# Second batch's experts 1 to 14: second layer with features in rows, on rounded halves

## What was changed

For experts 1 to 14 of the second batch the second layer keeps features in rows: w2 as weights, the hidden chunk (512 tokens) as moving data, each split into a rounded high half and the rounded rest, in three products. ScalarE's gelu writes back to PSUM; ScalarE (three of four chunks from the ninth on, before that all) or VectorE rounds it into the high half, and VectorE subtracts for the low half. The gates are stored as rows in DRAM and spread over the partitions by DMA; VectorE multiplies the expert's output by them and adds into a sum with features in rows, which TensorE transposes at the end. GpSimd splits the 14 experts' w2 into freed SBUF, from expert 12 of the first batch on. Hardware loops become unrolled code, the first batch's last norm moves from VectorE and the middle of ScalarE's order to its end and to GpSimd, and some copies of elimination factors in ScalarE's early order stand elsewhere.

```diff
+        TURNED = E - 2
+        LAG = 3
+        def second_slot(u):
+            whole, raw = ((AkkR, Akk), (AkvR, Akv), (MR, Mf), (PtR, Pt))[(u - 1) // 4]
+            h = 2 * ((u - 1) % 4)
+            return whole[:, h, :], whole[:, h + 1, :], raw[:, h + 1, :]
+        def rounded_by_vector(m):
+            return m % FC == 0 and m >= 2 * FC
...
+                if u == 1:
+                    sp.wait_ge(s["gT_sb"], 2)
+                    sp.dma_start(gate_rows, gatesT).then_inc(s["ld_gates"], 16)
+                    sp.wait_ge(s["ld_gates"], 16)
+                if u <= TURNED:
+                    if u > 2:
+                        sp.wait_ge(s["gated"], u - 2)
+                    sp.dma_start(gate_bc[:, k, :], gate_rows[u:u + 1, :].broadcast_to((P, S))).then_inc(ld_gb[k], 16)
...
+            def turned_down(m):
+                u, c = 1 + m // FC, m % FC
+                pe.wait_ge(s["low_ready"], m + 1)
...
+                high, low = (w[:, c * P:(c + 1) * P] for w in second_slot(u)[0:2])
+                o = PS[:, y_bank(u), :]
+                mm(o, high, hidH[:, m % FC, :], start=(c == 0), stop=False)
+                mm(o, high, hidL[:, m % FC, :], start=False, stop=False)
+                inc(mm(o, low, hidH[:, m % FC, :], start=False, stop=(c == FC - 1)), "yT_ready")
+            def turned_sums():
+                pe.wait_ge(s["gated"], TURNED)
+                for t in range(TB):
+                    last = nc.tensor.transpose(PS[:, 2, t * P:(t + 1) * P], accT[:, t * P:(t + 1) * P], ident)
...
-            with pe.Fori(0, E - 2, 2) as r:
-                for u in (0, 1):
-                    for c in range(FC):
-                        up_chunk(1, u + 1, c, r)
-                        down_block(1, u, c, r)
+            for m in range(TURNED * FC):
+                up_chunk(1, 1 + m // FC, m % FC)
+                if m < FC:
+                    down_block(1, 0, m)
+                if m >= LAG:
+                    turned_down(m - LAG)
             for c in range(FC):
                 up_chunk(1, E - 1, c)
-                down_block(1, E - 2, c)
+                if c < LAG:
+                    turned_down(TURNED * FC - LAG + c)
+            turned_sums()
             for t in range(TB):
-                down_block(1, E - 1, t, bank=LAST_BANKS[t])
+                last_block(t)
...
+            def turned_gelu(m):
...
+                A(h, h, ACT.Gelu, bias=b1_sb[:, u % 2, c:c + 1]).then_inc(s["gelu_ready"], 1)
+                if not rounded_by_vector(m):
+                    act.wait_ge(s["gelu_ready"], n + 1)
+                    act.wait_ge(s["yT_ready"], m - LAG) if m > LAG else act.wait_ge(s["y_ready"], E)
+                    nc.scalar.copy(hidH[:, c, :], h).then_inc(s["high_ready"], 1)
...
+            def second_split(u):
+                pool.wait_ge(ld_w2s[(u - 1) // 2], 32)
+                high, low, raw = second_slot(u)
+                step(Gp.tensor_tensor(high.rearrange("p (c n) -> p c n", c=FC),
+                                      raw.rearrange("p (c n) -> p c n", c=FC), bc(onesq[:], 1, FC), ALU.mult))
+                step(Gp.tensor_tensor(low, raw, f(high), ALU.subtract), "w2s_ready")
...
+            def turned_halves(m):
+                h = PS[:, h_bank(1, FC + m), :]
+                if rounded_by_vector(m):
+                    dve.wait_ge(s["gelu_ready"], FC * E + FC + m + 1)
+                    dve.wait_ge(s["yT_ready"], m - LAG)
+                    step(V.tensor_copy(hidH[:, m % FC, :], h), "high_dve")
+                else:
+                    dve.wait_ge(s["high_ready"], high_count(m))
+                V.tensor_tensor(hidL[:, m % FC, :], h, f(hidH[:, m % FC, :]), ALU.subtract).then_inc(s["low_ready"], 1)
+            def gate_product(u):
...
+                V.tensor_tensor(accT if u == 1 else y, y, gate_bc[:, u % 2, :], ALU.mult).then_inc(
+                    s["gated" if u == 1 else "gate_product"], 1)
+            def gate_sum(u):
+                if u > 1:
...
+                    V.tensor_tensor(accT, accT, PS[:, y_bank(u), :], ALU.add).then_inc(s["gated"], 1)
+            for m in range(TURNED * FC):
+                u = (m - LAG + 1) // FC if (m - LAG + 1) % FC == 0 else 0
+                if u:
+                    gate_product(u)
+                turned_halves(m)
+                if u:
+                    gate_sum(u)
...
+            gate_product(TURNED)
+            gate_sum(TURNED)
+            dve.wait_ge(s["acc_done"], TB * (E + 1 - NKEPT))
+            dve.wait_ge(s["accT_ready"], 1)
+            tt(flat(acc[:, 1]), flat(acc[:, 1]), PS[:, 2, :], ALU.add)
```

More of the change, by code:

```diff
@@ L51, in bc, with decoder_layer, rounded @@
     return v.broadcast_to(tuple(shape))
-def decoder_layer(nc, xTok, xT, ctxT, wqkv, wsmall, gw2, wo, cols, rowsb, xw, keysrw, b2, w1T, w2T, b1T, consts, out):
+def decoder_layer(nc, xTok, xT, ctxT, wqkv, wsmall, gw2, wo, cols, rowsb, xw, keysrw, b2, w1T, w2T, b1T, consts, gate_rows, out):
     ctx = ExitStack()
     with ctx:
+        place = {}
+        def rounded(name, shape, at):
+            return nc.alloc_sbuf_tensor_at(name, shape, F32R, offset=place[at])
         def sb(name, shape, dt=F32):
+            place[name] = -(-nc.sbuf_base // 32) * 32
             return ctx.enter_context(nc.sbuf_tensor(name, shape, dt))
@@ L183, in decoder_layer @@
         fin = x_sb
+        mv0 = sb("mv0", [P, TB, 2])
+        rstd0 = sb("rstd0", [P, TB])
         scratch = Pt[:].rearrange("p r s -> p (r s)")
@@ L201, in decoder_layer @@
         vx_ready vx_sb rc_ready ks_ready v_ready cE_ready kxS_ready ws_ready gslot_ready
-        dve_chain act_chain pool_chain factors_ready factors_kept last_pivot last_rows solved_last second_factors second_kept h_ready gelu_ready y_ready y_sb last_y_ready kept_done acc_done out_done fin_ready"""
+        dve_chain act_chain pool_chain factors_ready factors_kept last_pivot last_rows solved_last second_factors second_kept w2s_ready high_ready high_dve low_ready yT_ready gate_product gated ld_gates accT_ready first_stats first_rstd first_rows h_ready gelu_ready y_ready y_sb last_y_ready kept_done acc_done out_done fin_ready"""
         s = {n: sem(n) for n in names.split()}
@@ L207, in decoder_layer @@
         wh_ready = [sem(f"wh_ready_{i}") for i in range(2)]
+        ld_gb = [sem(f"ld_gb_{i}") for i in range(2)]
+        ld_w2s = [sem(f"ld_w2s_{i}") for i in range(E // 2 - 1)]
         block = ctx.enter_context(nc.Block())
@@ L312, in decoder_layer, with high_count @@
         NKEPT = len(KEPT_Y)
+        TURNED = E - 2
+        LAG = 3
+        hidH = rounded("hidR", [P, 2, FC, S], "hid")[:, 1]
+        hidL = rounded("OsbR", [P, FC, S], "Osb")
+        AkkR, AkvR = rounded("AkkR", [P, DH, S], "Akk"), rounded("AkvR", [P, DH, S], "Akv")
+        MR, PtR = rounded("MR", [P, DH, S], "M"), rounded("PtR", [P, FC, S], "Pt")
+        Mf = M[:].rearrange("p i j g -> p (i j g)")[:, 0:DH * S].rearrange("p (h n) -> p h n", n=S)
+        gate_bc = gateT
+        accT = fgt[:]
+        def second_slot(u):
[4 more added lines that the diff above has]
+            return m % FC == 0 and m >= 2 * FC
+        def high_count(m):
+            return sum(not rounded_by_vector(i) for i in range(m + 1))
         OUT_ORDER = (0, 2, 4, 6, 1, 3, 5, 7)
@@ L345, in second_weights, with loop_weights @@
                 sp.dma_start(w2_sb[:, k, :, :], of(w2T, e, "c n")).then_inc(ld_w2[k], 16)
[L347 to L351, removed]
+            def loop_weights(i, k):
+                second_weights(k, sp.snap(i * 2 + k), sp.snap(i * 2 + (k - 1)), sp.snap(i * (2 * FC) + FC * (k - 1)))
+                first_weights(k, sp.snap(i * 2 + (k + 2)), sp.snap(i * 2 + (k + 1)))
             sp.wait_ge(s["rep_sb"], NK - KEPT)
@@ L362, in _ @@
                 sp.dma_start(w2_sb[:, k, :, :], w2T[k]).then_inc(ld_w2[k], 16)
-            with sp.Fori(1, E // 2 - 1) as i:
+            with sp.Fori(1, 4) as i:
                 for k in range(2):
[L365 to L376, removed]
+                    loop_weights(i, k)
+            for u in range(8, E):
+                second_weights(u % 2, u, u - 1, FC * (u - 1))
+                first_weights(u % 2, (u + 2) % E, u + 1)
+                if u == 9:
+                    sp.wait_ge(s["oT_ready"], 2 * DH)
+                elif u == E - 1:
+                    sp.wait_ge(s["pv_done"], 40)
+                if u >= 9:
+                    for e in (2 * u - 17, 2 * u - 16):
+                        sp.dma_start(second_slot(e)[2], w2T[e].rearrange("p c n -> p (c n)")).then_inc(ld_w2s[u - 9], 16)
@@ new lines, in _ @@
+            second_weights(0, 0, E - 1, FC * (E - 1))
+            first_weights(0, 2, E + 1)
+            for u in range(1, E):
+                k = u % 2
+                if u == E - 1:
+                    second_weights(k, u, E, FC * (E + u - 1))
+                else:
+                    sp.wait_ge(s["gelu_ready"], FC * (E + u - 1))
```

(135 more changed lines are left out.)

## What the kernel has to compute

```python
# x: (2, 512, 128); w1: (16, 512, 128); w2: (16, 128, 512)
w = softmax(top4(logits))                                  # gates, zero elsewhere
hidden = gelu(einsum('bld,efd->blef', x, w1) + b1)         # first layer
exp_out = einsum('blef,edf->bled', hidden, w2) + b2        # second layer
fused = sum over the chosen experts of w * exp_out
x = layernorm(x + fused)
```

## Baseline

| what | value |
|---|---|
| time, median of 3 runs | 396.1 us (395.26 to 396.51) |
| the profiled execution | 398.28 us, its span 396.5 us |
| busy in the span | PE 355.6 us (90%), DVE 259.4 (65%), ACT 212.0 (53%), POOL 128.3 (32%) |
| 340 to 360 us (second batch's experts) | PE 20.00 of 20 us, DVE 4.44, ACT 8.79, POOL 7.68, granted clock 1.00 |
| second layer, both batches (line 656) | 1024 records, PE busy 135.3 us |
| first layer (lines 642 to 644) | 126 records each, PE busy 160.5 us |
| gelu (line 961) | 128 of 688 ns, ACT busy 86.7 us |

### Its profile

How to read it: one execution, slowest core, us unless ns; L and a number is a source line. 1 busy time by engine, 2 the same in 40 slices (tenths; PEclk the granted TensorE clock), 3 DMA queues, 4 the chain that set the end, 5 groups by cost and what they waited for, 6 DMA issues and landing times.

```text
span 396.5 us, 6156 instructions
## 1 busy us (share of the span) xinstructions
PE 355.6 (90%) x1988; PEld 262.8 (66%) x1988; DVE 259.4 (65%) x536; ACT 212.0 (53%) x374; POOL 128.3 (32%) x146
## 2 busy tenths in 40 slices
PE   8996753877979789999999998899999999999995
PEld 4353121223534559999687995489888999999995
DVE  4699987877999889999787775644552131312215
ACT  2574549415357475555397337667755444444444
POOL 5910875700500013535222222022224252434400
PEclk9999555899999999999999999999899999999999
DMA  6000000000310001222211111011112232313120
GB/s 188 31 0 3 0 0 1 0 0 4 105 54 0 2 0 55 84 78 103 58 53 55 53 55 53 1 55 54 55 56 59 101 81 79 104 56 106 53 80 26
DMA packets 17126, 19.82 MB, mean 50 GB/s; under 512 B 6456, under 2 KB 8400, under 8 KB 17104
## 3 DMA queue, kind: packets, MB, share of 16 engines
q1 hardware_dynamic: 17104, 19.55, 16.1%
HBM read 19.01 MB, written 0.52 MB: 49 GB/s over the span
## 4 chain that ended last, share of the span: by engine, by line
PE 72%; DVE 14%; ACT 11%; issue 3%; ACTq 0%; DVEq 0%
PE PS L656 26%; PE PS L642 7%; PE PS L643 7%; PE PS L644 7%; PE PS L435 3%; PE PS L519 2%; PE PS L532 2%; DVE PS L1190 2%; DVE nmx L1402 2%; PE PS L498 2%; PE PS L486 2%; PE PS L525 2%; PE PS L668 1%; ACT Pt L918 1%; ACT hid L961 1%
## 5 line engine op out<-in xcount | busy, mean ns | idle before, releaser
L656 PEld LDWEIGHTS PS<-wrep,hid 128*128 128x128 f32 x1024 | 133.7, 192 | 12.8 <-issue 1.6
L961 ACT ACTIVATE hid<-PS,b_sb 128x512 f32<-128x512 f32 x128 | 86.7, 688 | 95.5 <-PE PS L644 95.2
L656 PE MATMUL PS<-wrep,hid 128*128 128x128 f32 x1024 | 135.3, 276 | 0.9 <-DVE x L1486 0.5
L1160 POOL TENSOR_TENSOR w1H<-wrep,onesq 128x512 fp32r<-128x512 f32 x32 | 41.5, 1296 | 212.6 <-PE PS L644 191.4
L642 PE MATMUL PS<-x2H,w1H 128*128 128x512 f32 x126 | 60.5, 480 | 0.2 <-ACT hid L961 0.2
L1486 DVE SCALAR_TENSOR_TENSOR x<-PS,gslot,x 128x128 f32<-128x128 f32 x56 | 15.8, 344 | 60.5 <-PE PS L656 60.5
L643 PE MATMUL PS<-x2L,w1H 128*128 128x512 f32 x126 | 50.1, 397 | 0.0
L644 PE MATMUL PS<-x2H,w1L 128*128 128x512 f32 x126 | 49.9, 396 | 0.0
L1162 POOL TENSOR_TENSOR w1L<-wrep,w1H 128x512 fp32r<-128x512 f32 x32 | 41.4, 1295 | 2.5
L435 PE MATMUL PS<-xT_sb,wrep 128*128 128x512 f32 x52 | 28.7, 659 | 9.1 <-ACT PS L805 6.1
L1402 DVE TENSOR_REDUCE nmx<-PS 128x4 f32<-128x616 f32 x32 | 24.7, 796 | 5.4 <-PE PS L498 5.3
(11 more groups left out here) (261 smaller groups left out, 521.4 us busy)
## 6 DMA issues: line engine op xcount, KB each, us to landing
wrep<-in_w1T SPq DMA_DIRECT2D x32, 256.0 KB, 2.7
wrep<-in_w2T SPq DMA_DIRECT2D x32, 256.0 KB, 2.6
xT_sb<-in_xT SPq DMA_DIRECT2D x2, 256.0 KB, 2.6
x_sb<-in_xTok SPq DMA_DIRECT2D x1, 512.0 KB
b_sb<-in_b1T SPq DMA_DIRECT2D x32, 2.0 KB, 2.3
xw_sb<-in_xw SPq DMA_DIRECT2D x1, 256.0 KB, 4.3
out<-x_sb SPq DMA_DIRECT2D x1, 256.0 KB, 3.2
wqkv_sb<-in_wqkv SPq DMA_DIRECT2D x1, 192.0 KB, 2.4
```

The lines of the kernel that those rows point to most:

```text
L656: last = mm(PS[:, y_bank(u) if bank is None else bank, t * P:(t + 1) * P], hid[:, u % 2, c, t * P:(t + 1) * P], w2_sb[:, u % 2, c, :], sta ...
L961: A(hid[:, u % 2, c, :], PS[:, h_bank(b, n), :], ACT.Gelu, bias=b1_sb[:, u % 2, c:c + 1]).then_inc(s["gelu_ready"], 1)
L1160: Gp.tensor_tensor(chunks(w1H), chunks(w1_sb), bc(onesq[:], 1, FC), ALU.mult).then_inc(wh_ready[k], 1)
```

## Expected

TensorE was taken to set the pace of the second batch's expert stage before and, by little, after. From 396.1 us, less 12 in the chunks, plus 1.5 at the end: 385.6 us, range 382.5 to 389.5.

## Timing with the edit

The edit saved 2.9% of the run time.

The changed kernel took 384.96 us (median of 4 runs, 384.1 to 385.75) against 396.31 us before, measured beside it: a ratio of 0.9712, 95% interval 0.9671 to 0.9752, so 11.3 us less. The profiled execution after has a span of 382.5 us, 14.0 us under that of before.

A forecast was written before the change was run, and what follows sets the result against it.

The forecast's parts named there:

- a saving of 12 us in the expert chunks: Second batch's expert stage: 56 chunks at about 1.36 us instead of 1.60, 13.4 us at best, 12 taken.
- the switch: Old chunk's first layer: its 0.79 us also falls because the switch from unrounded to rounded products disappears.
- The size of the new chunk: Second batch's experts: three unbroken rounded products take 0.68 us, so a chunk costs about 1.36 us instead of 1.60.
- VectorE and ScalarE fit beneath: Per expert: ScalarE about 4.6 us, VectorE's seven operations some 5.1 with waits, beneath TensorE's 5.4.
- The strongest way to slower: Expert stage: VectorE's seven waiting operations stretch an expert to 6.6 us, about 399 us in all; chance of slower 0.04.
- The end: After the experts: last gate product and sum (1.4 us) partly beneath the last first-layer chunk, then transposes; 1.5 us added.
- The early copies: Early in the kernel: the rearranged factor copies may give a few tenths of a us back.

## Looking back

### Why the prediction was right

It foretold 385.6 us, from a saving of 12 us in the expert chunks and 1.5 us paid at the end; 384.96 was measured.

**The main cause.** TensorE set the pace of the second batch's experts before and sets it after, busy for 20.00 of 20 us in the middle of the stage in both, and the change made the second layer's share of a chunk cheaper: 0.89 us of unrounded products for a token block became 0.69 us of three rounded products. The chunk fell from 1.594 to 1.387 us, over 56 chunks 11.6 us. That TensorE's products alone carry this was tried both ways. With a fourth rounded product in each of these chunks the kernel took 398.9 us, 13.9 more than the changed one and all of the gain; with one product fewer, which leaves out the part of the hidden values' rest, it took 372.9, 12.0 less.

**Why the rounded products are cheaper.** Three products of 512 columns are 1,536 columns, 0.45 ns for each in the measured 0.69 us. A token block of the unrounded kind, four products of 128 columns, is recorded as eight matmuls and took 0.89 us. The Trainium skill, "FP8 and Floating Point Precision", section "TensorE Precision Notes", says that true FP32 makes four passes through the array. Four products by four passes by 128 columns would be 2,048 columns, 0.43 ns each in the measured 0.89 us, so the trace agrees. The rounded form leaves out the fourth pass, the rest by the rest. With that product put back as a fourth rounded one, a chunk took 1.63 us, no less than the 1.59 of the kernel before.

**The step that failed: the switch.** The prediction read the old chunk as 0.79 us of first layer and 0.81 of second, and put part of the saving down to a dearer start of rounded products behind unrounded ones. In the kernel before, with two first-layer chunks and then two token blocks, half as many switches, the pair still took 3.18 us and the kernel 395.0 against 395.8 (ratio interval 0.9958 to 1.0001). The switch costs nothing that shows. The two times add up if the first product's start is recorded while the block ahead of it still occupies the array: the shares are then 0.70 and 0.89, and all of the saving is the second layer's. The sum hardly suffered, since it used the whole chunk.

**The size of the new chunk** was taken as 1.36 us, from one stretch where three rounded products took 0.68. In the long run it is 1.387, so the 56 chunks gave 11.6 us, not 13.4 at best; the 12 that was put into the sum allowed for most of that. What makes a product 0.231 us here and 0.227 there was not tried.

**VectorE and ScalarE fit beneath, with more room than was thought.** VectorE's seven operations an expert were put at 5.1 us against 5.4. Recorded at 0.69 us, they start 0.60 apart where neither needs the other's result, 4.3 us in all, and with one TensorE product fewer VectorE kept an expert's pace of 4.61 us. The strongest way to slower, VectorE stretching an expert over 6.6 us, was far off; by its own numbers (396.1 + 14 x 0.2 + 1.5) it comes to 400.4 us, not 399. ScalarE was put at 4.6 us an expert; after the change it was busy for 15.68 of 20 us, 4.3 an expert.

**The end** was put at 1.5 us. TensorE stands for 1.0 us, until the last gate product and sum are done, then transposes for 0.5: 1.5 us in all, as foretold. From the first first-layer chunk of expert 1 to the last expert's first token block it was 96.4 us before (291.94 to 388.35) and is 85.6 now (288.47 to 374.09). What follows took 8.1 us and takes 8.4. So the expert stage gives 10.8 us and the end takes 0.3 of it back: 10.5 net, against the forecast 12 - 1.5. That the two agree to the tenth is partly luck. The chunks gave 11.6 and the end cost 1.5, which is 10.1; the stage gives 10.8 because a wait for VectorE's sums near its start, which made one chunk of the kernel before 0.7 us longer, is gone. The prediction had neither this nor the 0.3 us. That the wait left with the first batch's norm, which the change took off VectorE there, is likely and was not tried.

**The early copies** were put at a few tenths. With them alone back in their old place the kernel took 385.5 us, 0.6 to 0.8 more, which the scatter of the runs cannot tell from nothing; in single executions VectorE's wait for them was 0.3 or 2.0 us. They are the likeliest home of the 0.8 us between the expert stage's 10.5 and the measured 11.3, but that is not shown, and the gap itself is no firmer than the time of before: against 395.78 us, the median of the 21 runs of the kernel before that stood beside the experiments, the changed kernel is 10.8 us faster, which leaves 0.3. The profiled span fell by 14.0 us because the profiled execution of before had the 2.0 us wait and 1.4 us of delay ahead of it.

### What to carry to other kernels

Where TensorE runs without a gap, count columns and passes: an unrounded float32 product can be replaced by three rounded ones over as many columns, and here the saving, 0.20 of 0.89 us, was near the quarter that columns and passes say, as long as the work of splitting stays under TensorE's pace. Take what an engine needs from the distance between starts in a busy stretch, not from recorded durations, and a pair of neighbours from their sum: the border between two kinds of product is not where the records put it. Before a span is compared with another, look at where the two first differ; here 3.4 us of 14.0 were gone before the changed stage began.

### What the runs showed of the hardware that was not expected

VectorE's operations on 128 x 512 float32 values, recorded at 0.69 us, started 0.60 us apart behind one another, and 0.72 apart where one reads the other's result. The Trainium skill, "VectorE: DVE Perf Modes", section "The DRAIN you can't avoid", has the next operation wait until the pipeline is empty, and lets one that is not held start earlier. The trace shows both: by the recorded durations the independent pairs overlap by 0.09 us, and the dependent pair, in which the second operation waits for a semaphore of the first, does not overlap.

TensorE's granted clock in an early stage with few products (19 and 20 records in 18 us) differed between executions of like code: 0.50 from 42 to 60 us in one and 0.59 in two others, and a wait of VectorE for ScalarE was 2.0 us in the first and 0.3 in the others. Eight small products there took 1.86 us in the first and 1.03 in each of the others, and the two products behind them, which ScalarE waited for, 2.07 against 1.20 and 1.13.
